# Two mixture-of-experts routings rebuilt: experts from raw logits, token weights behind the rows of h, token terms on GpSimd, and the last expert by row tiles

## The diff under test

The two experts are picked on the raw logits (in three parts for routing 0, the first two parts during the recurrence). The softmax runs beside the placement, on GpSimd and ScalarE, and its result is stored as eight more columns behind each row of h in memory, so that the gather brings the weights with the row. The weight tables and their matmuls go. The multiplications that give the row numbers (idxv) go from VectorE to GpSimd. In routing 0 the totals come before the ranks, the tables of the tiles come after the row numbers, and the first expert's weights are loaded from the barrier on, without those tables. The weight of layer 0 is applied in the product with the gate, before the down product. Layer 1's recurrence beside the tiles begins one pair of tiles later. The barrier after routing 1 goes. The last group of the last expert makes its hidden parts first, in four buffers, and then the down products row tile by row tile, the tiles that can be empty first.

```diff
-        hbuf = [nc.dram_tensor(f"hbuf{l}", (HROWS, D), F32, kind="Internal").ap() for l in range(2)]
+        hbuf = [nc.dram_tensor(f"hbuf{l}", (HROWS, DW), F32, kind="Internal").ap() for l in range(2)]
...
+            def store_cw(l):
+                sp.wait_ge(s_cw, l + 1)
+                sp.dma_start(hbuf[l][0:S, D:DW].rearrange("(j p) e -> p j e", p=P), prob[:, :, :])\
+                  .then_inc(s_cws[l], 16)
+
             stage_ended(sp, end_c[0])
+
+            sp.dma_start(rgu[0][:, :, :].rearrange("p k f -> p (k f)"), gu[0]).then_inc(d_rgu[0], 16)
+            sp.dma_start(rdn[0][:, :, :].rearrange("p k f -> p (k f)"), dn[0]).then_inc(d_rdn[0], 16)
+            store_cw(0)
...
+            def token_terms(n):
+
+                l, j0, j1 = ROUTE[n]
+                js, nj = slice(j0, j1), j1 - j0
+                for k in range(2):
+                    rel = jrel[:, k * NT + j0:k * NT + j1]
+                    pl.wait_ge(s_hi, 2 * n + k + 1)
+                    g.tensor_tensor(idxv[l][:, k, js, 0, :], ohhi[l][:, k, js, :],
+                                    rel.unsqueeze(2).to_broadcast([P, nj, NG]), ALU.mult)
+                    g.tensor_tensor(idxv[l][:, k, js, 1, :], ohhi[l][:, k, js, :],
+                                    prel[:, k, js].unsqueeze(2).to_broadcast([P, nj, NG]), ALU.mult).then_inc(s_iv, 1)
...
+            shifted(0, 0, NT)
...
+            pl.wait_ge(s_ex, 4)
+            g.tensor_tensor(prob[:, :, :], prob[:, :, :],
+                            rowp[:, B * P:B * P + E].unsqueeze(1).to_broadcast([P, NT, E]), ALU.mult).then_inc(s_cw, 1)
+            token_terms(0)
             pl.wait_ge(s_zout, 16 * NZ)
+            pl.wait_ge(s_hs[0], 16 * B)
+            pl.wait_ge(s_cws[0], 16)
             pl.wait_ge(s_idx, 1)
...
+            token_terms(1)
+            shifted(1, 0, NT // 2)
             lo_w(w1c, f_wh1, f_wl1, 0, 0)
-            stage_ended(pl, end_c[1])
+            shifted(2, NT // 2, NT)
+            token_terms(2)
+            pl.wait_ge(s_ex, 7)
+            g.tensor_tensor(prob[:, :, :], ex9[:, :, 0:E], rsm[:, :].unsqueeze(2).to_broadcast([P, NT, E]), ALU.mult)\
+             .then_inc(s_cw, 1)
             lo_w(w2c, f_wh2, f_wl2, 0, 0)
+            pl.wait_ge(s_hs[1], 16 * NT)
+            pl.wait_ge(s_cws[1], 16)
             pl.wait_ge(s_idx, 2)
...
-            for j in range(NTX):
-                scatter_f(E - 1, j)
+            for n, j in enumerate(LAST):
+                scatter_f(E - 1, j, n)
...
+            def y_last(four, five):
+
+                def rows(j, c):
+                    for q in range(4):
+                        for a, w in ((hth, wch), (hth, wcl), (htl, wch)):
+                            last = m.matmul(bank[j][:, :], a[q][:, c:c + P], w2c(w, q // 2)[:, q % 2, :],
+                                            start=False, stop=False, skip_group_check=True)
+                    return last
...
+                with pe.If(five):
+                    rows(4, W4 + P)
+                mark()
+                with pe.If(five):
+                    rows(3, W4)
+                with pe.If(four):
+                    rows(3, W3)
+                mark()
+                for j in range(3):
+                    rows(j, j * P).then_inc(f_y, 1)
...
+                if n == NQ:
+                    pick(0, 0, TB)
...
+            pick(0, TB, 3 * TB)
+            pick(0, 3 * TB, NT)
+            masks(0)
             stage_ended(dve, end_c[0])
-            choose(0)
-            weight_parts(0)
             place(0)
-            dve.wait_ge(s_hs[0], 16 * B)
             one_hots(0)
             tokens_of_slots(0)
-            weight_terms(0)
+            tile_tables()
...
             def lo_x(t, p):
                 dve.wait_ge(d_xh, t + 1)
+                ex = dve.value_load(eidi[0:1, bass.ds(t, 1)], min_val=0, max_val=E - 1)
+                v.tensor_copy(wd[:, p:p + 1], xr[p][:, bass.ds(ex + D, 1)])
...
-                    v.tensor_tensor(ga[:, :], ga[:, :], UP[:, :], ALU.mult).then_inc(d_act, 1)
+                    dve.wait_ge(d_xl, t + 1)
+                    v.scalar_tensor_tensor(ga[:, :], ga[:, :], wd[:, p:p + 1], UP[:, :], ALU.mult, ALU.mult)\
+                     .then_inc(d_act, 1)
...
                 if j == ROUTE_A:
-                    choose(1)
+                    pick(1, 0, NT // 2)
+                    masks(1)
                 if j == ROUTE_B:
-                    weight_parts(1)
                     place(1)
                     one_hots(1)
-                    weight_terms(1)
-            stage_ended(dve, end_c[1])
-            choose(2)
-            weight_parts(2)
+            pick(1, NT // 2, NT)
+            masks(2)
             place(2)
             one_hots(2)
+            dve.wait_ge(s_ex, 5)
+            v.tensor_reduce(sm[:, :], ex9[:, :, 0:E], AX.X, ALU.add).then_inc(s_sm, 1)
             tokens_of_slots(1)
-            weight_terms(2)
+            expert_sizes()
```

More of the change, by code:

```diff
@@ L96, in adaln_moe_kernel @@
         prel = sb("prel", [P, 2, NT], F32)
-        wpart = sb("wpart", [P, 3, 2, NT], BF16)
         idx = [sb(f"idx{l}", [P, NG], I32) for l in range(2)]
-        wts = [sb(f"wts{l}", [P, NG], F32) for l in range(2)]
+        idxt = sb("idxt", [P, NG], F32)
+        wd = sb("wd", [P, 2], F32)
+        wf = sb("wf", [P, 2, NTX], F32)
         par = sb("par", [P, 5 * KD + 2 * KD * E], F32)
@@ L306, in adaln_moe_kernel @@
         f_yo = sem("F_y_added")
-        end_c = [sem(f"routing_ended{l}") for l in range(2)]
+        end_c = [sem("routing_ended")]
         end_d = sem("layer0_ended")
@@ L380, in _ @@
                 sp.wait_ge(s_euo[p], 16 * NQ // 2)
-            sp.wait_ge(s_hs[0], 16 * B)
+            for n, src in (("kT", fs_t), ("ek", ek_d), ("e21", eu_d)):
+                sp.dma_start(cD[n][:, :], src[0]).then_inc(c_in, 16)
             def load_gu(t, p):
@@ L570, in _ @@
             pl.wait_ge(s_xo, 16 * B)
+            pl.wait_ge(d_hdn, 1)
+            for k in range(KD):
+                last = g.tensor_tensor(wdn[:, 3, k, :], rdn[0][:, k, :], wdn[:, 2, k, :].bitcast(F32), ALU.subtract)
+            last.then_inc(d_ldn, 1)
+            pl.wait_ge(s_tab, 5)
             def lo_dn(t, p):
@@ L972, in _, with totals @@
                     sums(q)
+            def totals():
+                for j in range(NT):
+                    last = m.matmul(TOT[:, 0:E], ones[:, :], msk[:, j, :], start=(j == 0), stop=(j == NT - 1))
+                last.then_inc(s_tot, 1)
             def ranks(n):
@@ L977, in ranks @@
                 pe.wait_ge(s_mk, n + 1)
+                if l == 0:
+                    totals()
                 m.matmul(RK[:, j0 * E:j1 * E], tri[:, :], msk[:, j0:j1, :].rearrange("p j e -> p (j e)"),
@@ L984, in ranks @@
                                     start=False, stop=(j == j1 - 2), skip_group_check=True)
-                if j1 == NT:
-                    for j in range(NT):
-                        last = m.matmul(TOT[:, 0:E], ones[:, :], msk[:, j, :], start=(j == 0), stop=(j == NT - 1))
                 last.then_inc(s_rk, 1)
+                if l == 1 and j1 == NT:
+                    totals()
             def slot_tokens(n):
@@ L1001, in slot_tokens @@
                     last.then_inc(s_idxp, 1)
-            def slot_weights(n):
-                l, j0, j1 = ROUTE[n]
-                for k in range(2):
-                    pe.wait_ge(s_wv, 2 * n + k + 1)
-                    for j in range(j0, j1):
-                        last = m.matmul(WTSB[l], ohlo[l][:, k, j, :],
-                                        wtsv[l][:, k, j, :, :].rearrange("p n g -> p (n g)"),
-                                        start=(j0 == 0 and k == 0 and j == 0), stop=(j1 == NT and k == 1 and j == NT - 1),
-                                        skip_group_check=True)
-                if j1 == NT:
-                    last.then_inc(s_wtp, 1)
             stage_ended(pe, end_c[0])
@@ L1088, in _ @@
             stage_d(0, True, False)
[L1089 to L1090 removed]
+            with pe.Fori(1, 3) as i:
+                stage_d(i, False, False)
+            with pe.Fori(3, NQ + 3) as i:
                 stage_d(i, False, True)
[L1092 removed]
             stage_d(NQ + 3, False, False, False)
@@ L1118, in turn_xg, with hidden_part @@
                 turn_rows(txb, lambda k: xg[n][:, k * P:(k + 1) * P]).then_inc(f_tx, 1)
-            def hidden1(f, sub, wp, xp, four, five, not_four):
-                def part(h, c, n):
-                    for k in range(KD):
-                        for i, (w, a) in enumerate(((wch, XTh), (wch, XTl), (wcl, XTh))):
-                            last = m.matmul(HB[h][:, 0:n], w1c(w, wp)[:, k, sub * P:(sub + 1) * P],
-                                            a[:, xp, k, c:c + n], start=(k == 0 and i == 0),
-                                            stop=(k == KD - 1 and i == 2), skip_group_check=True)
-                    return last
+            def hidden_part(bank_, sub, wp, xp, c, n):
```

(152 more changed lines are left out.)

446 lines of the change are left out of this document (167 added, 279 removed).

## The computation

```python
# a layer: h = sigmoid(x) * (forward + backward scan) / (their denominators), scaled
# layer 0, experts of 512 x (2*512) and 512 x 512, no limit on rows per expert
h_n    = h * rsqrt(mean(h * h) + EPS) * D ** -0.5 * router_scale
probs  = softmax(h_n @ gate_w);  w, idx = top_k(probs, 2);  w = w / sum(w)
y      = (gelu(h @ gate) * (h @ up)) @ down            # of each chosen expert
out    = sum over the 2 experts of w * per_expert_scale * y
# layer 1, experts of 512 x 2048 and 2048 x 512, at most 640 rows per expert
probs  = softmax(h @ Wg);        gate_vals, idx = top_k(probs, 2)
pos    = rank of the (row, choice) pair within its expert; kept = pos < 640
y      = relu(h @ w1) @ w2
out    = sum over the 2 experts of gate_vals * kept * y
# the result of a layer is added to its x
```

## Where the time went without the edit

| what | before |
|---|---|
| measured, median of 3 | 1502.46 us |
| the profiled execution's own time | 1501.14 us |
| its span in the trace | 1499.4 us |
| TensorE busy | 1284.1 us, 86% |
| VectorE / ScalarE / GpSimd busy | 674.3 / 563.9 / 802.7 us |
| granted TensorE clock, mean of the span | 0.918 |
| 145 to 200 us: TensorE / VectorE busy, clock | 15.87 / 45.12 us, 0.56 |
| 200 to 590 us: TensorE / VectorE busy, clock | 351.95 / 291.55 us, 0.95 |
| 640 to 690 us: TensorE / VectorE busy, clock | 30.25 / 28.30 us, 0.50 |
| 690 to 720 us: TensorE / VectorE busy, clock | 15.90 / 15.50 us, 0.58 |
| 720 to 1450 us: TensorE / VectorE busy, clock | 710.59 / 166.55 us, 1.00 |
| 1450 to 1500 us: TensorE / VectorE busy, clock | 15.30 / 3.07 us, 0.69 |

### One profiled run, no edit

The page is one execution under the profiler, slowest core; times in us unless marked ns, Lnnn a source line. Parts: engine busy times, 40 slices in busy tenths (PEclk is TensorE's granted clock), DMA queues, the critical chain, the costliest instruction groups (busy, mean ns, idle before and its releaser), DMA issues.

```text
span 1499.4 us, 21908 instructions
## 1 busy us (share of the span) xinstructions
PE 1284.1 (86%) x6117; PEld 1048.4 (70%) x6118; DVE 674.3 (45%) x1187; ACT 563.9 (38%) x1024; POOL 802.7 (54%) x568
## 2 busy tenths in 40 slices
PE   4987279898988888474999999999899999999990
PEld 1444258787867777473899899787787878788880
DVE  4997887888877753155112212213131221312220
ACT  6755233434343344231223323334352333434430
POOL 6994266677775764003333643655657465563652
PEclk9998589999999999655999999999999999999995
DMA  7453334645646563752221531533535343352422
GB/s 243 151 196 113 127 89 109 169 116 164 172 110 187 154 198 87 206 191 63 92 84 57 141 86 68 141 113 116 137 124 144 111 134 105 119 149 84 116 89 35
DMA packets 63771, 190.82 MB, mean 127 GB/s; under 512 B 6800, under 2 KB 14992, under 8 KB 53392
## 3 DMA queue, kind: packets, MB, share of 16 engines
q1 hardware_dynamic: 43472, 143.72, 27.7%
q0 software_dynamic: 17920, 41.95, 14.8%
q10 hardware_dynamic: 2304, 4.20, 0.8%
HBM read 253.02 MB, written 46.92 MB: 200 GB/s over the span
## 4 chain that ended last, share of the span: by engine, by line
PE 57%; POOL 11%; DMA 11%; issue 11%; DVE 7%; ACT 2%; POOLq 1%; DVEq 1%; PEld 1%; ACTq 0%; PEldq 0%; SPq 0%
PE bank L1126 20%; PE bank L1149 20%; PE bank L1040 9%; DMA out<-yo,idx 5%; PE bank L921 3%; DMA out<-yb,idx 3%; DMA rgu<-gu 2%; POOL wcl L633 1%; POOL A_ek L521 1%; POOL A_e L527 1%; POOL A_ekv L524 1%; POOL wdn L581 1%; POOL A_t L537 1%; PE bank L933 1%; PE bank L1042 1%
## 5 line engine op out<-in xcount | busy, mean ns | idle before, releaser
L633 POOL TENSOR_TENSOR wcl<-wrw,wch 128x1024 fp32r<-128x1024 f32 x128 | 319.9, 2509 | 364.9 <-ACT wch L860 364.7
L1634 DVE SCALAR_TENSOR_TENSOR htl<-bank,hth 128x512 fp32r<-128x512 f32 (+1 forms) x256 | 130.9, 553 | 516.8 <-ACT hth L878 516.8
L878 ACT ACTIVATE hth<-bank 128x512 fp32r<-128x512 f32 (+1 forms) x256 | 111.7, 489 | 444.6 <-PE bank L1126 444.6
L1126 PE MATMUL bank<-XTh,wch 128*128 128x512 f32 (+2 forms) x640 | 226.6, 354 | 17.3 <-POOL wcl L633 7.8
L1126 PE MATMUL bank<-XTh,wcl 128*128 128x512 f32 (+2 forms) x640 | 223.1, 349 | 0.0
L1126 PE MATMUL bank<-XTl,wch 128*128 128x512 f32 (+2 forms) x640 | 222.8, 348 | 0.0
L1149 PE MATMUL bank<-wch,hth 128*128 128x512 f32 x512 | 202.6, 396 | 7.5 <-DVE bank L1660 4.0
L1149 PE MATMUL bank<-wch,htl 128*128 128x512 f32 x512 | 201.7, 394 | 0.0
L1149 PE MATMUL bank<-wcl,hth 128*128 128x512 f32 x512 | 201.2, 393 | 0.0
L1040 PE MATMUL bank<-wgu,xth 128*128 x592 | 173.8, 418 | 19.6 <-issue 10.3
L1040 PEld LDWEIGHTS bank<-wgu,xth 128*128 128x128 f32 x592 | 116.5, 202 | 47.7 <-issue 24.5
(11 more groups left out here) (234 smaller groups left out, 2025.4 us busy)
## 6 DMA issues: line engine op xcount, KB each, us to landing
rgu<-gu SPq DMA_DIRECT2D x42, 2048.0 KB
wrw<-wc SPq DMA_DIRECT2D x64, 1024.0 KB, 4.8
rdn<-dn SPq DMA_DIRECT2D x41, 1024.0 KB
A_kT<-fs_t SPq DMA_DIRECT2D x16, 256.0 KB, 2.9
sgT<-x_t SPq DMA_DIRECT2D x4, 1024.0 KB, 7.0
ek_d<-A_ek SPq DMA_DIRECT2D x16, 256.0 KB, 2.2
eu_d<-A_e SPq DMA_DIRECT2D x16, 256.0 KB, 2.7
hbuf<-h_rows SPq DMA_DIRECT2D x4, 1024.0 KB, 7.8
```

The costliest lines, as they stand in the source:

```text
L633: g.tensor_tensor(half_of(wcl, p), half_of(wrw, p), half_of(wch, p).bitcast(F32), ALU.subtract)\
L878: s.activation(hth[p][:, c:c + n], HB[h][:, 0:n], ACT.Relu).then_inc(f_hh, 1)
L1126: last = m.matmul(HB[h][:, 0:n], w1c(w, wp)[:, k, sub * P:(sub + 1) * P], a[:, xp, k, c:c + n], start=(k == 0 and i == 0), stop=(k == KD - ...
L1634: v.scalar_tensor_tensor(htl[p][:, c:c + n], HB[h][:, 0:n], 0.0, hth[p][:, c:c + n].bitcast(F32), ALU.max, ALU.subtract).then_inc(f_hl, 1)
```

## Forecast, written ahead of the run

TensorE was taken to bound the tile stages, and chains of waits through VectorE and final additions the two routings and the end; 14 + 9 + 6.5 - 3 = 26.5 us gained gives 1476 us, range 1463 to 1490.

## On the chip

Faster: a run takes 1.5% less time than it did.

The changed kernel took 1474.49 us (median of 4 runs, 1473.86 to 1478.18) against 1501.93 us for the kernel before (median of 4 runs, 1496.55 to 1504.30): the medians lie 27.4 us apart. The ratio given with its interval, 0.9845 (95%: 0.9821 to 0.9869), is a somewhat smaller gain, 23 us (20 to 27). The forecast was 1476 us.

What follows compares the result with a forecast made beforehand.

Steps and rivals of the forecast that it cites:

- four terms: Whole program: 14 us in routing 0, 9 in routing 1, 6.5 at the end, minus 3 for weight reads; sum 26.5 us.
- these stretches: The two routings and the end: TensorE mostly idle, so what leaves there should reach the program's end nearly whole.
- Routing 0, forecast 14 us: Squares to first gelu: softmax, picking, weights, tile tables and idxv products leave VectorE's chain or move; 14 us gained.
- waits for weights: Row numbers to first gelu, 13.4 us: left unchanged, since tables move in while weight terms and these waits leave.
- 4 us for the tile tables and the products for the row numbers that left VectorE: Routing 0, placement to row numbers, 17.6 us: 4 us net gained, allowing for GpSimd being slower at the products.
- where 10 us were counted: Routing 0, squares to placement: nearly all 11 us leave or run during the recurrence; about 1 us stays.
- Routing 1, forecast 6 us in the rows of h with its first half and 3 us in its second half: Routing 1: 6 us gained in the first half, 3 us net in the second, together 9 us.
- The first term: Routing 1, first half: weight terms of 2.41 us plus softmax and weight parts leave; 6 us gained.
- where 6 us were counted: Routing 1, second half, 17.5 us from logits to row numbers: about 6 us leave.
- where 3 us were charged: Routing 1, second half: the gather must wait for the stored weights to land, which gives 3 us back.
- The end, forecast 6.5 us: Last group: with empty tiles first, the chain of five output additions starts about 6.5 us earlier.
- Reading a weight for each tile on VectorE, charged at 3 us: Tile stage: VectorE, 75% busy there, reads a weight for each of 40 tiles; a 3 us loss.

## Looking back

### Why the prediction was right

The forecast was 1476 us (1463 to 1490), with a sum of 26.5 us in four terms. Measured were 1474.49 us against 1501.93 us, a ratio of 0.9845 (0.9821 to 0.9869), and 27.0 us between the two traces. The main cause is the one that it named: the two routings hold TensorE up by a chain on VectorE, and softmax and weights left that chain, in routing 0 most of the picking too. With softmax and all work on weights left out of the kernel before (experts picked on the raw logits, every weight 0.5), the kernel took 1482.64 us (ratio 0.9904). Its trace gained 15.2 us of the 26.6 us that the whole change gains in the routings and the rows between them. What the forecast did not see is that routing 0 had two chains of nearly the same length, and that its gain of 12.6 us needed both of them shortened.

In the points below, the squares are the last step of layer 0's recurrence, the placement gives each row its slot, the row numbers say which row of h each slot takes, and the first gelu is the first activation in the tiles of layer 0's experts.

- **TensorE is idle in these stretches, so what leaves their chains reaches the end.** Right. TensorE's busy time stayed (1284.1 and 1284.4 us), the span fell by 27.0 us, and the gains stand in the routings (12.6, 9.6 and 4.4 us) and in the last group.

- **Routing 0, forecast 14 us.** Measured 12.6 us, but the step was incomplete. It followed one chain, VectorE's to the row numbers, and left the 13.4 us from there to the first gelu as they were; "waits for weights" were said to leave them, without a chain or a price. There was a second chain of nearly the same length: the load of the first expert's weights waited for the tile tables. In the kernel before, ScalarE stood still for it. Its instructions there, in order of time (start us, us, engine, line, operation, tiles, idle time before and what ended it):

```profile
172.37 0.20 ACT L774 ACTIVATE tick<-tick 1x1 f32<-1x1 f32 x1 [23.98 <-DMA rgu<-gu]
173.12 3.62 ACT L777 ACTIVATE wgu<-rgu 128x4096 f32 x1 [0.54 <-issue]
```

  The high parts of those weights were done at 176.7 us, hardly after the row numbers at 175.2 us. With the load put back behind the tables in the kernel after, the first gelu came 41.1 us after the squares in place of 29.8 us, nearly the 42.4 us of before, though the row numbers stayed early. With the early load alone in the kernel before, the first gelu came at 42.4 us, unchanged, and the ratio was 1.0007 (0.9989 to 1.0025). Without softmax and weights, but with the late load, it came at 37.2 us. Only the shorter chain and the earlier load together give the 12.6 us; that the forecast came near it is in part luck.

- **Of those 14 us, 4 us for the tile tables and the products for the row numbers that left VectorE.** Mis-sized. From the placement to the row numbers the chain fell by 2.2 us only, from 18.1 to 15.9 us, for GpSimd took 9.7 us for the four products that VectorE had made in 3.2 us, and VectorE's own one-hots slowed from 2.28 to 3.35 us each beside them. With the products put back on VectorE the row numbers came 1.5 us sooner (15.2 us after the squares in place of 16.7 us). Ahead of the placement 10.1 us were gained where 10 us were counted, and 0.3 us behind the row numbers where nothing was counted.

- **Routing 1, forecast 6 us in the rows of h with its first half and 3 us in its second half.** Measured 9.6 and 4.4 us. The first term counted the weight terms and a part of the softmax and was too small: leaving out softmax and weights alone gave 7.8 us there. Most of the other 1.8 us is, by the chains of waits, the barrier that left; the forecast gave it no price, and no run leaves it out alone. In the kernel before it stands in the chain of waits ahead of the second half's logits (PEldq L313):

```profile
675.83 0.99 PEld bank L996 x16
676.82 1.82 PEldq L313
678.67 0.24 DVE lgs L1322
```

  Without softmax and weights 1.4 us of it stayed on the chain; in the kernel after, VectorE takes these logits 0.03 us after their last product. The products on GpSimd are not the cause, since putting them back on VectorE changed this stage by 0.2 us. In the second half the row numbers came 4.8 us sooner after the logits (18.0 and 13.2 us) where 6 us were counted. The stored weights did hold the gather up as foreseen: the row numbers were there at 673.7 us, the store landed at 675.6 us, and the first gather began at 676.5 us. But from the row numbers to the first hidden product it was only 0.4 us longer (14.6 and 15.0 us), where 3 us were charged.

- **The end, forecast 6.5 us.** Measured 5.2 us by the two traces (from the second of the last group's four hidden parts, where the two orders part, to the first addition 16.85 and 11.66 us), and 5.2 us by the run with the end put back. The hidden parts in a row leave the last one's high and low parts uncovered: TensorE ended them at 1436.4 us and went on at 1438.46 us, 2.1 us that the forecast did not subtract.

- **Reading a weight for each tile on VectorE, charged at 3 us.** In the two traces the tiles took 1.0 us longer. Over all traces it is more: in the four with the tile loop of the kernel after they took 435.0 to 439.8 us (437.7 on average), in the three with that of the kernel before, one of them without weights, 432.8 to 436.4 us (434.2). That is some 3.5 us, about what was charged. That the reads cause it no run shows: layer 1's recurrence beside the tiles also begins one pair later. The copy took 0.15 us for each of 40 tiles.

- **Not foreseen: the first stage, 3.0 us longer.** Its squares ended at 149.2 us in place of 146.2 us. In four traces with the code after it was 145.7 to 149.6 us (148.3 on average), in three with the code before 143.2 to 146.2 us (144.4), and between 20 and 140 us ScalarE's wait for the stores of the second exponential was 24.2 to 26.0 us against 20.4 to 23.0 us. So some of it is likely the change (one buffer for the denominators in place of two, and wider rows of h, are new there), but no run has these parts alone, and the cause stays open.

So the mechanism was right, and the total was right within 2 us because the terms' errors cancel, which is luck. In the pair of traces the forecast had 1.4 us too much in routing 0 and 1.3 us at the end, missed 3.0 us in the first stage, had 5.0 us too little in routing 1, charged 2.0 us too much for the tiles, and missed 1.1 us lost in the long product stretch and 0.2 us gained behind the first addition. With the averages over all traces for the first stage and the tiles the gain would be some 23.5 us, close to the 23 us of the ratio.

### What to carry to other kernels

Where a stage starts on several inputs, follow each of them back, not only the one that the chain of waits shows: here weights and row numbers arrived within 2 us of one another, so that neither fix alone gave what both gave: 5.2 us without softmax and weights, nothing with the early load, 12.6 us with the whole change. Work that does not decide an address, such as a softmax whose order the logits already give, can go beside the chain and travel with the data that it belongs to. And moving work to an idle engine pays only if that engine does not hold up the one that it relieves; read the durations of both while they overlap.

### What the runs showed of the hardware

VectorE and GpSimd slowed one another where both worked on operands in on-chip memory. The row one-hot of 128x2048 took 2.28 us alone on VectorE and 3.35 us beside GpSimd's products; a product of 128x640 took 1.25 us on GpSimd when VectorE was through with the one-hots and up to 3.30 us beside them. The Trainium skill, page "SBUF — State Buffer", section "Who interferes with whom", says that a VectorE instruction with two inputs in that memory contends with a GpSimd instruction that reads it, because its second input comes through the read interface that the two share. These traces agree: the one-hot reads two such inputs, and beside one another it grew by 1.07 us and the product by up to 2.05 us.

The store of the weights, 64 KB in pieces of eight numbers, landed 3.0 us after its issue in routing 1, and 8.2 us after it in routing 0, where it stood behind 3 MB of expert weights on the same queue. Rows of 520 numbers in place of 512 did not slow the gathers: from issue to landing they took 4.3 us after and 4.4 us before in layer 0, and 3.6 us in both in layer 1 (medians of 40 each).
